# Cross attention: VectorE's late pieces ahead of the first two maxima; causal attention: undivided probabilities turned, output rows scaled by VectorE

## The chip, the cores and the metric

The kernel runs as one program on one core of a Trainium2 chip. The core has five engines that matter here, each with its own instruction stream: TensorE (PE in the rows; its weight loads are PEld), VectorE (DVE), ScalarE (ACT), GpSimd (POOL) and SyncE (SP, which issues the DMA transfers). The metric is the device time of one execution in microseconds; the median of the runs shown is compared.

## The reference

A two-layer decoder block on x (2 sequences of 512 tokens, 128 features, fp32). Each step is a residual, with a layer norm ahead of it. The two steps that the change touches:

```python
# layer 0, cross attention: queries = LN(x), keys/values = LN(ctx) tokens and the latents, 8 heads
sim = jnp.einsum('bhid,bhjd->bhij', q * DH ** -0.5, k)
out = jnp.einsum('bhij,bhjd->bhid', jax.nn.softmax(sim, axis=-1), v)
x = x + out.transpose(0, 2, 1, 3).reshape(b, -1, INNER) @ Wo + bo
# layer 1, causal attention, 8 heads that share one k and one v
scores = jnp.einsum('bhqd,bkd->bhqk', q, k) * scale
probs = jax.nn.softmax(jnp.where(causal, scores, finfo.min), axis=-1)
attn = jnp.einsum('bhqk,bkd->bhqd', probs, v)
x = x + jnp.transpose(attn, (0, 2, 1, 3)).reshape(B, T, H * D) @ Wo
```

Around them stand a linear attention (first), a gated mixture of experts (between the two), a small cross attention and a routed mixture of eight experts (after).

## The kernel before

The work goes in stages on one core: linear attention to 44.9 us, cross attention to 225, the gated network to 276, causal attention to 404.6, the routed experts to 522.2. Heads are numbered in one row: 0 to 15 are the cross attention's (8 of sequence 0, then 8 of sequence 1), 16 to 31 the causal attention's. Every engine has a program of its own, written out by hand, in which one loop runs over the heads; semaphores join them. Nothing is planned at run time. The tables X_LATE, F_ITEMS and D_LATE name, for each head, "late pieces": bits of the stage before or after (a layer norm's statistics "stats", its normalisation "hat", its transposition "turnx", the split into high and low halves "split", keys, weight splits, and near the end the small cross attention E and the router M of sequence 0). Each engine looks up the pieces that it has a part in and runs them at its place in the loop. In D_LATE a head has three such places: start, middle and end.

Scores and queries use a product of high and low halves (three matmuls for one), so most operands exist as a pair, such as q_hi and q_lo with q_lo = q_full - q_hi.

**Cross attention, one head gh.** There are 592 columns of keys (512, then 77, padded), four row tiles of 128 queries, taken in the order of ORDER, and five key chunks. TensorE turns (transposes) the probabilities in chunks 0 and 1 of head gh, computes scores(gh+1, 0), projects head gh-1, runs its late pieces, weighs chunk 0 with the values, turns chunk 2, computes scores 1, weighs chunk 1, turns chunk 3, computes scores 2, turns chunk 4 (77 keys, x_turn, L1514), computes scores 3, weighs chunk 2, computes the queries of gh+2, and weighs chunks 3 and 4. The turn of chunk k waits for pT_lo of chunk k-2, since the two share a bank. ScalarE's order is uT of gh-1, the casts pT_hi 0 and 1, late pieces, exp 0, pT_hi 2, exp 1, pT_hi 3, pT_hi 4, exp 2, exp 3, q_hi. Scores have two banks, so scores 2 wait for exp 0 and scores 3 for exp 1. VectorE's order is x_turned_lo 0 and 1 (pT_lo, L1103), the late pieces named in U_READERS, max_scores 0 and 1 (L1082), all other late pieces, x_turned_lo 2, the reciprocals of row tile 0, max 2, and so on to q_lo. GpSimd divides: normalise (L484) multiplies each row tile of probabilities by rdenom, and the turn waits for it (probs_ready).

**Causal attention, one head gh.** Row tile i has (i+1) x 128 keys. TensorE: d_turn 0 and 1 of gh, scores(gh+1, 0), project(gh-1), start pieces, d_weigh 0, d_turn 2, queries(gh+2), scores 1, weigh 1, turn 3, scores 2, middle pieces, weigh 2, scores 3, end pieces, weigh 3. VectorE: d_turned 1 (a pT copy, L1111), max 0, start pieces, reciprocals 0, max 1, d_query(gh+2) (q_full, L1066), d_turned 3, reciprocals 1, max 2, middle pieces, max 3, d_query_lo(gh+2) (q_lo, L1073), reciprocals 2, end pieces. GpSimd: split_w(gh+3) (L474, L477), start pieces, normalise 0 and 1 of gh+1, middle pieces, normalise 2 and 3, end pieces, one half of a weight split of the last stage (m_split, L488 or L494). All 8 heads of a sequence add into one bank, D_W_BANK (project); after the eighth, x_add puts the bank onto x (L1048). d_turn waits for probs_ready, scores(gh+2, 0) for q_ready.

Of the kernel before, what the change touches and what calls it, by code (L numbers as in the profile page):

```python
# [80 lines left out]
def chunks(first, end):  # L81
# [11 lines left out]
U_READERS = {"tokens", "E_kv", "X_bias", "F_gate"}  # L93
# [6 lines left out]
    ("chunk", 17), ("values", 0), ("queries", 16), ("chunk", 18), ("q_lo", 16), ("chunk", 19), ("queries", 17), ("chunk", 20),  # L100
    ("q_lo", 17), ("chunk", 21), ("scores", 16, 0), ("chunk", 22), ("scores", 16, 1), ("chunk", 23), ("scores", 16, 2), ("scores", 16, 3)]
# [24 lines left out]
def build(nc, t):  # L126

    ctx = ExitStack()
    with ctx:
# [56 lines left out]
        def tiled(ap):  # L186
# [36 lines left out]
        uT = [sb(f"uT{p}", [P, S]) for p in range(2)]  # L223
        neg_max, sums = sb("neg_max", [P, 2, NT]), sb("sums", [P, 2, NT])
# [72 lines left out]
            "s_mm", "max_ready", "exp_done", "denom_ready", "rdenom_ready", "probs_ready"))  # L297
        t_mm, pT_hi_s, pT_lo_s, pT_act, pT_dve, v_mm, u_ready, o_mm = (sem(n) for n in (
# [17 lines left out]
        stored = sem("stored")  # L316

# [13 lines left out]
        class Head:  # L331
# [14 lines left out]
            def sum_groups(self):  # L346

                return [(0, 1), (1, 2), (2, 3), (3, 4)] if self.kind == "X" else [(0, 1), (1, 2), (2, 4)]
# [80 lines left out]
        def _(pool):  # L429
# [48 lines left out]

            def normalise(gh, j):
                hd, i = Head(gh), ORDER[j]  # L480
                part = [first <= j < end for first, end in hd.sum_groups()].index(True)
                pool.wait_ge(rdenom_ready, hd.sum_group0() + part + 1)
                n = S + C if hd.kind == "X" else hd.keys(i)
                g.tensor_scalar(probs[hd.p][:, i, 0:n], probs[hd.p][:, i, 0:n], rdenom[:, hd.p, i:i + 1], 1.0,  # L484
                                ALU.mult, ALU.mult).then_inc(probs_ready, 1)
# [97 lines left out]
            def f_queries(gh):  # L583
                if gh == HEADS:
                    split_w(HEADS + 2)

            do["queries"] = f_queries
            do["scores"] = normalise
            follow(do, F_ITEMS)
            for gh in range(HEADS, 2 * HEADS):  # L590
                more = gh + 1 < 2 * HEADS
                start, middle, end = D_LATE.get(gh, [[], [], []])
                if gh + 3 < 2 * HEADS:
                    split_w(gh + 3)
                follow(do, start)
                if more:
                    normalise(gh + 1, 0)
                if more:
                    normalise(gh + 1, 1)
                follow(do, middle)  # L600
                if more:
                    normalise(gh + 1, 2)
                    normalise(gh + 1, 3)
                follow(do, end)
                m_split(gh - HEADS)
# [250 lines left out]
        def _(dve):  # L856
# [186 lines left out]
            def x_add(kind, b):  # L1043

                bias, _ = W_OF[kind]
                dve.wait_ge(o_mm, (HEADS if kind == "D" else 0) + H * (b + 1))
                dve.wait_ge(x_written[b], bias)
                v.tensor_tensor(x[b][:], tiled(bank[X_W if kind == "X" else D_W_BANK]), x[b][:],  # L1048
                                ALU.add).then_inc(x_written[b], 1)
# [18 lines left out]

            def d_query_lo(gh):

                p = gh % 2
                dve.wait_ge(q_hi_s, gh + 1)
                v.tensor_tensor(q_lo[p][:], q_full[p][:], q_hi[p][:], ALU.subtract).then_inc(q_ready, 1)  # L1073
# [10 lines left out]
            def reciprocals(gh, part):  # L1084
# [6 lines left out]
                if hd.kind == "X":  # L1091
# [4 lines left out]
                    total = denom[:, hd.p, i:i + n]  # L1096
                v.reciprocal(rdenom[:, hd.p, i:i + n], total).then_inc(rdenom_ready, 1)  # L1097
# [141 lines left out]
            for gh in range(HEADS):  # L1239
# [3 lines left out]
                late = X_LATE.get(gh, [])  # L1243
                follow(do, [item for item in late if item[0] in U_READERS])
# [3 lines left out]
                follow(do, [item for item in late if item[0] not in U_READERS])  # L1248
# [15 lines left out]
            def d_scores(gh, j):  # L1264
                max_scores(gh, j)
                if j == 1:
                    reciprocals(gh, 0)
                    reciprocals(gh, 1)
                elif j == NT - 1:
                    reciprocals(gh, 2)  # L1270

            do["queries"], do["q_lo"] = d_query, d_query_lo
            do["scores"] = d_scores
            follow(do, F_ITEMS)
            for gh in range(HEADS, 2 * HEADS):
# [6 lines left out]
                if more:  # L1282
                    reciprocals(gh + 1, 0)
                    max_scores(gh + 1, 1)
# [3 lines left out]
                if more:  # L1288
                    reciprocals(gh + 1, 1)
                    max_scores(gh + 1, 2)  # L1290
# [3 lines left out]
                if gh + 2 < 2 * HEADS:  # L1294
                    d_query_lo(gh + 2)
                if more:
                    reciprocals(gh + 1, 2)
# [25 lines left out]
        def _(pe):  # L1323
# [8 lines left out]

            def tile_of(bk, i, n=P):
                return bank[bk][:, i * n:(i + 1) * n]
# [217 lines left out]
            def d_turn(gh, k):  # L1552
                hd = Head(gh)
                c = hd.chunk(k)
                pe.wait_ge(probs_ready, gh * NT + k + 1)
# [18 lines left out]
            def project(gh):  # L1574
# [4 lines left out]
                if hd.h == 0 and hd.b:  # L1579
                    pe.wait_ge(x_written[0], W_OF[hd.kind][1])  # L1580
                for i in range(NT):
                    last = mm(tile_of(bk, i), uT[hd.p][:, i * P:(i + 1) * P], w[:, hd.h, :], hd.h == 0 and i == 0,
                              hd.h == H - 1)
# [296 lines left out]
```

## Time and profile before

| | |
|---|---|
| median of 3 runs | 523.4 us (522.63, 523.4, 524.25) |
| the profiled execution | 524.01 us, of which the span is 522.2 |
| granted TensorE clock, mean | 0.999 of full speed |
| busy share of the span | PE 94%, PEld 80%, DVE 59%, ACT 54%, POOL 33% |
| chain that ended last, by engine | PE 78%, DVE 12%, ACT 4%, issue 3%, POOL 2%, DMA 1% |
| GpSimd's normalise (L484), all stages | 128 instructions, 82.8 us busy, 153.7 us idle ahead of them |

The span runs from the first to the last instruction of the trace; every row below is in microseconds from its start. A busy time is the time in which at least one instruction of an engine runs, so overlapping instructions count once. In brackets behind a row stands how long the engine idled before it and whose result it then waited for.

### The profile page before, as it was taken

To read this page: it belongs to the slowest core of one execution; us is meant where nothing else is said; L and a number is where in the kernel's file an instruction comes from. 1 tells how busy PE (TensorE), PEld (TensorE's weight loads), DVE (VectorE), ACT (ScalarE), POOL (GpSimd) and SP (SyncE) were. 2 spreads that over 40 slices of the span, in tenths; PEclk is the share of its full clock that TensorE was granted. 3 is DMA by queue.
4 is the path that set the end of the run, shared out by engine and by line. 5 is a ranking of instruction groups with operands and counts; after the bars stand their busy time and mean duration, and the time that the engine had idled before them with its cause. 6 is when DMAs were issued, how large, how long until landed. Compare 5 with 4: busy or idle time off the path is not lost.

```text
span 522.2 us, 8988 instructions
## 1 busy us (share of the span) xinstructions
PE 488.9 (94%) x3156; PEld 416.7 (80%) x3156; DVE 305.7 (59%) x861; ACT 283.0 (54%) x599; POOL 174.3 (33%) x274
## 2 busy tenths in 40 slices
PE   3999998989999899998899999999999899999997
PEld 2787887878888788888787877877767789998996
DVE  4377766776677677743445767676687232643111
ACT  1356565655565666665436565555545456474442
POOL 4133432333533235531503664565564010200000
PEclk9999999999999999999999999999999999999999
DMA  8900000000000003000800000000000000000000
GB/s 221 310 10 1 1 2 1 1 1 2 0 1 1 2 6 87 0 1 13 241 2 0 21 8 16 20 21 21 1 22 2 0 1 2 0 1 21 1 1 21
DMA packets 17585, 14.17 MB, mean 27 GB/s; under 512 B 2915, under 2 KB 14469, under 8 KB 17541
## 3 DMA queue, kind: packets, MB, share of 16 engines
q1 hardware_dynamic: 17541, 13.60, 9.2%
q8 instruction: 26, 0.43, 0.3%
q14 instruction: 18, 0.15, 0.1%
HBM read 13.07 MB, written 0.52 MB: 26 GB/s over the span
## 4 chain that ended last, share of the span: by engine, by line
PE 78%; DVE 12%; ACT 4%; issue 3%; POOL 2%; DMA 1%; DVEq 0%; ACTq 0%; POOLq 0%
PE psum L1325 68%; PE psum L1514 6%; PE psum L1560 3%; DVE neg_max L1082 2%; PE psum L1339 1%; DVE pT_lo L1103 1%; DVE xhat L878 1%; ACT h_full L644 1%; DVE bn L867 1%; POOL rstd L444 1%; ACT L644 1%; DMA x<-x_dram 1%; ACT e_p L669 0%; DVE mv L871 0%; POOL probs L484 0%
## 5 line engine op out<-in xcount | busy, mean ns | idle before, releaser
L484 POOL TENSOR_SCALAR probs<-probs,rdenom 128x589 f32<-128x589 f32 (+4 forms) x128 | 82.8, 651 | 153.7 <-DVE rdenom L1097 153.4
L763 ACT ACTIVATE probs<-psum,neg_max 128x592 f32<-128x592 f32 (+4 forms) x128 | 82.2, 642 | 85.7 <-DVE neg_max L1082 85.5
L1082 DVE TENSOR_REDUCE neg_max<-psum 128x1 f32<-128x592 f32 (+4 forms) x128 | 80.1, 626 | 45.2 <-PE psum L1325 44.9
L1325 PE MATMUL psum<-k_hi,q_hi 128*128 128x296 f32 (+1 forms) x192 | 70.2, 366 | 2.8 <-DVE q_lo L1073 1.9
L644 ACT ACTIVATE h_full<-psum,M_b 128x512 f32<-128x512 f32 x64 | 43.7, 689 | 45.3 <-PE psum L1325 44.5
L1103 DVE TENSOR_TENSOR pT_lo<-psum,pT_hi 128x512 fp32r<-128x512 f32 (+1 forms) x80 | 53.0, 680 | 21.7 <-ACT pT_hi L772 21.7
L1325 PEld LDWEIGHTS psum<-M_w,h_full 128*128 128x128 f32 x512 | 62.1, 192 | 2.7
L1325 PE MATMUL psum<-M_w,h_full 128*128 128x128 f32 x512 | 62.3, 275 | 0.0
L1325 PE MATMUL psum<-k_hi,q_lo 128*128 128x296 f32 (+1 forms) x192 | 58.7, 305 | 0.0
L1325 PE MATMUL psum<-k_lo,q_hi 128*128 128x296 f32 (+1 forms) x192 | 58.6, 305 | 0.0
L1325 PE MATMUL psum<-z_hi,w_hi 128*128 128x512 f32 x120 | 56.0, 466 | 0.9 <-ACT h_full L644 0.8
L772 ACT CAST pT_hi<-psum 128x512 fp32r<-128x512 f32 (+1 forms) x80 | 45.1, 584 | 19.3 <-PE psum L1514 19.3
L1514 PE MATMUL psum<-consts,probs 128*128 128x128 f32 (+1 forms) x320 | 46.5, 275 | 6.3 <-DVE pT_lo L1103 5.9
L1514 PEld LDWEIGHTS psum<-consts,probs 128*128 128x128 f32 (+1 forms) x320 | 38.0, 142 | 15.7 <-DVE pT_lo L1103 8.4
L1325 PE MATMUL psum<-pT,values 128*128 128x128 f32 (+3 forms) x128 | 47.6, 454 | 0.8 <-DVE pT L1111 0.8
L1325 PE MATMUL psum<-z_lo,w_hi 128*128 128x512 f32 x120 | 47.4, 395 | 0.0
L1325 PE MATMUL psum<-z_hi,w_lo 128*128 128x512 f32 x120 | 47.3, 394 | 0.0
L1325 PEld LDWEIGHTS psum<-k_hi,q_hi 128*128 128x128 f32 x192 | 36.3, 189 | 7.4 <-ACT probs L763 4.3
L1309 DVE SCALAR_TENSOR_TENSOR x<-psum,gates,x 128x128 f32<-128x128 f32 x64 | 18.0, 344 | 41.2 <-PE psum L1325 41.1
L1325 PEld LDWEIGHTS psum<-k_lo,q_hi 128*128 128x128 f32 x192 | 36.4, 190 | 2.5
L1325 PEld LDWEIGHTS psum<-k_hi,q_lo 128*128 128x128 f32 x192 | 36.2, 188 | 0.7
L1325 PE MATMUL psum<-pT_hi,tok_hi 128*128 128x512 f32 x64 | 26.7, 417 | 4.7 <-DVE tok_lo L913 1.4
(238 smaller groups left out, 906.1 us busy)
## 6 DMA issues: line engine op xcount, KB each, us to landing
M_w<-M_w_dram SPq DMA_DIRECT2D x8, 256.0 KB, 2.7
F_W1e<-F_W1e_dram SPq DMA_DIRECT2D x4, 256.0 KB, 2.8
F_W2e<-F_W2e_dram SPq DMA_DIRECT2D x4, 256.0 KB, 3.0
x<-x_dram SPq DMA_DIRECT2D x2, 256.0 KB, 3.1
X_WqT<-X_WqT_dram SPq DMA_DIRECT2D x1, 512.0 KB, 7.4
X_WkT<-X_WkvT_dram SPq DMA_DIRECT2D x1, 512.0 KB, 8.9
X_WvT<-X_WkvT_dram SPq DMA_DIRECT2D x1, 512.0 KB, 5.2
X_Wo<-X_Wo_dram SPq DMA_DIRECT2D x1, 512.0 KB, 6.4
```

What stands on the lines that cost most here:

```text
L444: g.tensor_tensor(rstd[:, b], var_eps[:, b], minus_half[:], ALU.pow).then_inc(ln_rstd, 1)
L484: g.tensor_scalar(probs[hd.p][:, i, 0:n], probs[hd.p][:, i, 0:n], rdenom[:, hd.p, i:i + 1], 1.0, ALU.mult, ALU.mult).then_inc(probs_ready, 1)
L644: a.activation(h_full[g % 4][:], src, func, bias=bias).then_inc(h_gelu, 1)
L763: a.activation(dst, src, ACT.Exp, bias=neg_max[:, hd.p, i:i + 1], accum_out=sums[:, hd.p, i:i + 1]).then_inc(exp_done, 1)
L772: a.copy(pT_hi[k][0:n, :], bank[X_T[k % 2]][0:n, :]).then_inc(pT_hi_s, 1)
L867: last = v.bn_stats(bn[:, b, i, :], x[b][:, i, :])
L1082: v.tensor_reduce(neg_max[:, hd.p, i:i + 1], scores, axes, ALU.max, negate=True).then_inc(max_ready, 1)
L1103: v.tensor_tensor(pT_lo[k][0:n, :], bank[X_T[k % 2]][0:n, :], pT_hi[k][0:n, :], ALU.subtract).then_inc(pT_lo_s, 1)
L1309: last = v.scalar_tensor_tensor(x[b][:, i, :], bank[M_Y[u % 2]][:, i * P:(i + 1) * P], gates[b][:, i, e:e + 1], x[b][:, i, :], ALU.mult, A ...
L1325: return nc.tensor.matmul(out, lhsT, rhs, start=start, stop=stop, skip_group_check=True)
L1514: return nc.tensor.transpose(bank[X_T[k % 2]][0:n, i * P:(i + 1) * P], probs[gh % 2][:, i, k * P:k * P + n], ident)
L1560: last = nc.tensor.transpose(bank[D_T[k % 2]][:, i * P:(i + 1) * P], probs[hd.p][:, i, c * P:(c + 1) * P], ident)
```

## The change

In cross attention, VectorE runs all late pieces of a head right behind x_turned_lo 1, in the order of the table, ahead of max 0 and max 1. The set U_READERS goes.

In causal attention the probabilities are no longer divided. d_turn waits for exp_done, and GpSimd's normalise is gone from this stage. In its place every head's projection stands alone in D_W_BANK (project starts the bank afresh for each head), and d_add on VectorE adds it onto x, with each row multiplied by its reciprocal: four scalar_tensor_tensor of 128x128 a head, x = psum * rdenom + x. d_add(gh-1) runs in iteration gh behind max 3; the eighth head of sequence 0 is added where x_add stood (start of head 24), that of sequence 1 at the beginning of the last stage, each with a copy of one column (d_done) that reports x as written. project(gh) waits for d_add(gh-1), by the semaphore d_added. The three groups of reciprocals become one of four rows, which waits for the d_add ahead of it. q_lo of the causal heads moves from VectorE (d_query_lo) to GpSimd (split_q), behind the start pieces; that of heads 16 and 17 too, in the gated network.

```diff
@@ -90,15 +90,14 @@
     12: [("split", "F", 0), ("F_gate", 0)], 14: [("F_split", 0, 0)], 15: [("F_split", 0, 1)]}
-U_READERS = {"tokens", "E_kv", "X_bias", "F_gate"}
 X_FILL = [[("hidden", 0)], [("hidden", 1)], [("chunk", 0)], [("chunk", 1)], [("chunk", 2)]]
...
     ("chunk", 14), ("turnx", "D", 0), ("chunk", 15), ("split", "D", 0), ("chunk", 16), ("keys", "D", 0),
-    ("chunk", 17), ("values", 0), ("queries", 16), ("chunk", 18), ("q_lo", 16), ("chunk", 19), ("queries", 17), ("chunk", 20),
-    ("q_lo", 17), ("chunk", 21), ("scores", 16, 0), ("chunk", 22), ("scores", 16, 1), ("chunk", 23), ("scores", 16, 2), ("scores", 16, 3)]
+    ("chunk", 17), ("values", 0), ("queries", 16), ("chunk", 18), ("chunk", 19), ("queries", 17), ("chunk", 20), ("chunk", 21),
+    ("scores", 16, 0), ("chunk", 22), ("scores", 16, 1), ("chunk", 23), ("scores", 16, 2), ("scores", 16, 3)]
 late_d = late_chain(0)
@@ -345,7 +349,7 @@

-                return [(0, 1), (1, 2), (2, 3), (3, 4)] if self.kind == "X" else [(0, 1), (1, 2), (2, 4)]
+                return [(0, 1), (1, 2), (2, 3), (3, 4)] if self.kind == "X" else [(0, NT)]

@@ -476,12 +480,16 @@

+            def split_q(gh):
+
+                p = gh % 2
+                pool.wait_ge(q_hi_s, gh + 1)
+                g.tensor_tensor(q_lo[p][:], q_full[p][:], q_hi[p][:], ALU.subtract).then_inc(q_ready, 1)
+
             def normalise(gh, j):
                 hd, i = Head(gh), ORDER[j]
-                part = [first <= j < end for first, end in hd.sum_groups()].index(True)
-                pool.wait_ge(rdenom_ready, hd.sum_group0() + part + 1)
-                n = S + C if hd.kind == "X" else hd.keys(i)
-                g.tensor_scalar(probs[hd.p][:, i, 0:n], probs[hd.p][:, i, 0:n], rdenom[:, hd.p, i:i + 1], 1.0,
+                pool.wait_ge(rdenom_ready, hd.sum_group0() + j + 1)
+                g.tensor_scalar(probs[hd.p][:, i, 0:S + C], probs[hd.p][:, i, 0:S + C], rdenom[:, hd.p, i:i + 1], 1.0,
                                 ALU.mult, ALU.mult).then_inc(probs_ready, 1)
@@ -581,26 +589,20 @@
             def f_queries(gh):
+                split_q(gh)
                 if gh == HEADS:
...
             do["queries"] = f_queries
-            do["scores"] = normalise
             follow(do, F_ITEMS)
             for gh in range(HEADS, 2 * HEADS):
-                more = gh + 1 < 2 * HEADS
                 start, middle, end = D_LATE.get(gh, [[], [], []])
...
                 follow(do, start)
-                if more:
-                    normalise(gh + 1, 0)
-                if more:
-                    normalise(gh + 1, 1)
+                if gh + 2 < 2 * HEADS:
+                    split_q(gh + 2)
                 follow(do, middle)
-                if more:
-                    normalise(gh + 1, 2)
-                    normalise(gh + 1, 3)
                 follow(do, end)
@@ -1042,11 +1044,29 @@

+                if kind == "D":
+                    return d_add(HEADS + H * (b + 1) - 1)
                 bias, _ = W_OF[kind]
-                dve.wait_ge(o_mm, (HEADS if kind == "D" else 0) + H * (b + 1))
+                dve.wait_ge(o_mm, H * (b + 1))
                 dve.wait_ge(x_written[b], bias)
-                v.tensor_tensor(x[b][:], tiled(bank[X_W if kind == "X" else D_W_BANK]), x[b][:],
-                                ALU.add).then_inc(x_written[b], 1)
+                v.tensor_tensor(x[b][:], tiled(bank[X_W]), x[b][:], ALU.add).then_inc(x_written[b], 1)
+
+            def d_add(gh):
+
+                hd = Head(gh)
+                dve.wait_ge(o_mm, gh + 1)
+                dve.wait_ge(rdenom_ready, hd.sum_group0() + 1)
+                if hd.h == 0:
+                    dve.wait_ge(x_written[hd.b], W_F)
+                else:
+                    dve.wait_ge(d_added, gh - HEADS)
+                for i in range(NT):
+                    last = v.scalar_tensor_tensor(x[hd.b][:, i, :], tile_of(D_W_BANK, i), rdenom[:, hd.p, i:i + 1],
+                                                  x[hd.b][:, i, :], ALU.mult, ALU.add)
+                last.then_inc(d_added, 1)
+                if hd.h == H - 1:
+                    dve.wait_ge(d_added, gh - HEADS + 1)
+                    v.tensor_copy(d_done[:, hd.b:hd.b + 1], x[hd.b][:, 0, 0:1]).then_inc(x_written[hd.b], 1)

@@ -1065,12 +1085,6 @@
                                        ALU.add).then_inc(q_first, 1)
-
-            def d_query_lo(gh):
-
-                p = gh % 2
-                dve.wait_ge(q_hi_s, gh + 1)
-                v.tensor_tensor(q_lo[p][:], q_full[p][:], q_hi[p][:], ALU.subtract).then_inc(q_ready, 1)

@@ -1094,6 +1108,8 @@
                     total = denom[:, hd.p, i:i + n]
+                elif gh >= HEADS + 2:
+                    dve.wait_ge(d_added, gh - HEADS - 1)
                 v.reciprocal(rdenom[:, hd.p, i:i + n], total).then_inc(rdenom_ready, 1)
@@ -1240,12 +1256,10 @@
                 x_turned_lo(gh, 1)
-                late = X_LATE.get(gh, [])
-                follow(do, [item for item in late if item[0] in U_READERS])
+                follow(do, X_LATE.get(gh, []))
                 if more:
...
                     max_scores(gh + 1, 1)
-                follow(do, [item for item in late if item[0] not in U_READERS])
                 x_turned_lo(gh, 2)
@@ -1263,13 +1277,10 @@
                 max_scores(gh, j)
-                if j == 1:
+                if j == NT - 1:
                     reciprocals(gh, 0)
-                    reciprocals(gh, 1)
-                elif j == NT - 1:
-                    reciprocals(gh, 2)
-
-            do["queries"], do["q_lo"] = d_query, d_query_lo
+
+            do["queries"] = d_query
             do["scores"] = d_scores
@@ -1280,21 +1291,19 @@
                 if more:
-                    reciprocals(gh + 1, 0)
                     max_scores(gh + 1, 1)
...
                 if more:
-                    reciprocals(gh + 1, 1)
                     max_scores(gh + 1, 2)
...
                     max_scores(gh + 1, 3)
-                if gh + 2 < 2 * HEADS:
-                    d_query_lo(gh + 2)
+                if gh % H:
+                    d_add(gh - 1)
                 if more:
-                    reciprocals(gh + 1, 2)
+                    reciprocals(gh + 1, 0)
                 follow(do, end)
@@ -1552,7 +1558,7 @@
                 c = hd.chunk(k)
-                pe.wait_ge(probs_ready, gh * NT + k + 1)
+                pe.wait_ge(exp_done, gh * NT + k + 1)
                 n = 2 * (gh - HEADS) + k // 2
@@ -1576,11 +1582,14 @@
                 pe.wait_ge(u_ready, gh + 1)
-                if hd.h == 0 and hd.b:
-                    pe.wait_ge(x_written[0], W_OF[hd.kind][1])
-                for i in range(NT):
-                    last = mm(tile_of(bk, i), uT[hd.p][:, i * P:(i + 1) * P], w[:, hd.h, :], hd.h == 0 and i == 0,
-                              hd.h == H - 1)
+                if hd.kind == "D":
+                    if gh > HEADS:
+                        pe.wait_ge(d_added, gh - HEADS)
+                elif hd.h == 0 and hd.b:
+                    pe.wait_ge(x_written[0], W_X)
+                for i in range(NT):
+                    last = mm(tile_of(bk, i), uT[hd.p][:, i * P:(i + 1) * P], w[:, hd.h, :],
+                              i == 0 and (hd.kind == "D" or hd.h == 0), hd.kind == "D" or hd.h == H - 1)
                 last.then_inc(o_mm, 1)
```

## Rows read from the trace of the kernel before

**Rows 1.** Busy time by stage: window, length, busy us (count) by engine, clock, DMA

```profile
44.90:225.00 180.10, 168.91 (x1093) 147.08 (x1093) 129.65 (x320) 109.88 (x235) 69.74 (x105) 1.00 0.03 8
225.00:276.00 51.00, 47.85 (x317) 42.56 (x316) 22.15 (x56) 25.90 (x40) 12.91 (x15) 1.00 0.23 66
276.00:404.60 128.60, 124.79 (x779) 97.39 (x777) 92.74 (x262) 71.63 (x206) 71.70 (x117) 1.00 0.04 13
```

**Rows 2.** TensorE's waits, cross attention: us in total, times, longest

```profile
PE psum L1514 <- DVE pT_lo L1103: 5.9, 9, 1.4
```

**Rows 3.** TensorE's waits, causal attention

```profile
PE psum L1325 <- DVE q_lo L1073: 1.9, 3, 1.0
```

**Rows 4.** Timeline, TensorE, "hat" head: start, duration, line, tiles, [idle before <- releaser]

```profile
62.45 0.38 PE L1325 MATMUL psum<-k_hi,q_hi 128*128 128x296 f32 x1
...
63.08 0.30 PE L1325 MATMUL psum<-k_lo,q_hi 128*128 128x296 f32 x1
63.22 0.29 PE L1325 MATMUL psum<-k_hi,q_lo 128*128 128x296 f32 x1
64.06 0.66 PE L1514 MATMUL psum<-consts,probs 128*77 128x128 f32 x4 [0.55 <-DVE pT_lo L1103]
```

**Rows 5.** Timeline, VectorE, the same head

```profile
59.67 0.77 DVE L1082 TENSOR_REDUCE neg_max<-psum 128x1 f32<-128x592 f32 x1
61.61 0.78 DVE L1082 TENSOR_REDUCE neg_max<-psum 128x1 f32<-128x592 f32 x1 [1.17 <-PE psum L1325]
62.30 1.11 DVE L878 TENSOR_SCALAR xhat<-x,mv,rstd 128x128 f32<-128x128 f32 x4
63.31 0.69 DVE L1103 TENSOR_TENSOR pT_lo<-psum,pT_hi 128x512 fp32r<-128x512 f32 x1
```

**Rows 6.** Timeline, ScalarE, the same head

```profile
60.47 0.76 ACT L763 ACTIVATE probs<-psum,neg_max 128x592 f32<-128x592 f32 x1 [1.55 <-DVE neg_max L1082]
...
61.22 0.58 ACT L772 CAST pT_hi<-psum 128x512 fp32r<-128x512 f32 x1
```

**Rows 7.** Timeline: VectorE in head 3, TensorE in head 12

```profile
84.70 0.69 DVE L913 TENSOR_TENSOR tok_lo<-psum,tok_hi 128x512 fp32r<-128x512 f32 x1 [0.97 <-ACT tok_hi L632]
...
192.81 0.50 PE L1325 MATMUL psum<-pT_hi,tok_hi 128*128 128x512 f32 x1 [0.26 <-DVE f_lg L918]
```

**Rows 8.** Groups of causal attention, VectorE, GpSimd: count | busy us, mean ns

```profile
L1073 DVE TENSOR_TENSOR q_lo<-q_full,q_hi 128x512 fp32r<-128x512 f32 x14 | 9.6, 682 | 0.0
...
L494 POOL TENSOR_TENSOR w_lo<-M_w,w_hi 128x512 fp32r<-128x512 f32 x8 | 10.2, 1275 | 0.1
```

**Rows 9.** Group of the last stage, VectorE

```profile
L1309 DVE SCALAR_TENSOR_TENSOR x<-psum,gates,x 128x128 f32<-128x128 f32 x64 | 18.0, 344 | 41.2 <-PE psum L1325 41.1
```

**Rows 10.** Timeline, a steady causal head: ScalarE, VectorE, TensorE

```profile
307.62 0.62 ACT L778 CAST q_hi<-q_full 128x512 fp32r<-128x512 f32 x1
...
308.98 0.68 DVE L1073 TENSOR_TENSOR q_lo<-q_full,q_hi 128x512 fp32r<-128x512 f32 x1
...
309.81 0.47 PE L1325 MATMUL psum<-k_hi,q_hi 128*128 128x512 f32 x1
...
310.65 0.78 PE L1325 MATMUL psum<-D_Wo,uT 128*128 128x128 f32 x5
```

**Rows 11.** Timeline, causal head with "stats": ScalarE, VectorE, TensorE

```profile
345.76 0.62 ACT L778 CAST q_hi<-q_full 128x512 fp32r<-128x512 f32 x1
...
347.83 0.26 DVE L1082 TENSOR_REDUCE neg_max<-psum 128x1 f32<-128x128 f32 x1
...
348.83 0.47 PE L1325 MATMUL psum<-k_hi,q_hi 128*128 128x512 f32 x1 [0.71 <-DVE q_lo L1073]
```

**Rows 12.** Timeline, VectorE, start of the last stage

```profile
417.04 0.69 DVE L1054 TENSOR_TENSOR x<-psum,x 128x512 f32<-128x512 f32 x1 [4.02 <-PE psum L1325]
```

**Rows 13.** Timeline, GpSimd, the same operation in two causal heads

```profile
290.58 0.19 POOL L442 TENSOR_SCALAR var_eps<-mv 128x4 f32<-128x4 f32 x1 [0.25 <-DVE mv L871]
...
348.00 0.74 POOL L442 TENSOR_SCALAR var_eps<-mv 128x4 f32<-128x4 f32 x1 [0.92 <-DVE mv L871]
```

More of the change, by code:

```diff
@@ L223, in build @@
         uT = [sb(f"uT{p}", [P, S]) for p in range(2)]
+        d_done = sb("d_done", [P, B])
         neg_max, sums = sb("neg_max", [P, 2, NT]), sb("sums", [P, 2, NT])
@@ L297, in build @@
             "s_mm", "max_ready", "exp_done", "denom_ready", "rdenom_ready", "probs_ready"))
+        d_added = sem("d_added")
         t_mm, pT_hi_s, pT_lo_s, pT_act, pT_dve, v_mm, u_ready, o_mm = (sem(n) for n in (
@@ L316, in build, with tile_of @@
         stored = sem("stored")
+        def tile_of(bk, i, n=P):
+            return bank[bk][:, i * n:(i + 1) * n]
         def ln_index(stage, b):
@@ L1331, in mm3 @@
                 return mm(out, l_lo, r_hi, False, stop)
-            def tile_of(bk, i, n=P):
-                return bank[bk][:, i * n:(i + 1) * n]
             def turnx(stage, b):
```

## The prediction

> **What bounds the kernel now.** I read the busy time by stage first, then TensorE's waits by stage, then single heads on the timeline. By stage [rows 1], TensorE is busy 168.91 of 180.10 us in cross attention, 47.85 of 51.00 in the gated network and 124.79 of 128.60 in causal attention: it is the bound, and the change leaves its work as it is. So an edit can only give back time in which TensorE stands. In cross attention that is mostly one wait: the fifth turn of the probabilities (128x77 tiles, L1514) waits for VectorE's pT_lo nine times, 5.9 us in all, 1.4 at most [rows 2]. In causal attention it is q_lo, 3 times, 1.9 us [rows 3]; GpSimd's division is not among TensorE's waits there, so taking it away gives nothing by itself: GpSimd's 71.70 us [rows 1] lie beside a full TensorE.
>
> **Part 1: late pieces ahead of the two maxima (cross attention).** Nothing is added or removed; a piece goes from behind max 1 to ahead of max 0. Take the head with the piece "hat". TensorE's last score matmul starts at 63.22, its spacing is 0.14 (63.08 to 63.22), so the turn could start at 63.36; it starts at 64.06 [rows 4]: 0.70 lost (the row shows 0.55, as the matmul before it was still draining). VectorE shows why [rows 5]: max 0 at 59.67, 1.17 idle for the next scores, max 1 at 61.61, the piece at 62.30, and only at 63.31 pT_lo. The idle 1.17 is where the piece can go. Its step is 63.31 - 62.30 = 1.01.
>
> What is late next is the other branch. Max 0 comes 1.01 later, and with it ScalarE's exp 0 and the cast pT_hi behind it [rows 6]. From max 0 to the turn this chain takes: 59.67 to 60.47 (exp starts) 0.80, to 61.22 (cast starts) 0.75, cast 0.58, a hop of 0.05, pT_lo to turn 64.06 - 63.31 = 0.75; 2.93 in all. TensorE itself goes from 59.67 to 63.36, 3.69. The slack is 0.76, and a piece with a step d costs d - 0.76 after the change against d - 0.31 now (1.01 - 0.70). Each piece longer than 0.76 gives 0.45, whatever its length. Six of the nine waits of [rows 2] are such: stats, hat, limits, stats, hat and a weight split, each of them between hat's 0.55 and the 1.4 of "limits": 6 x 0.45 = 2.7. The short pieces, "keys" and an x add (steps under 0.76, at most 0.36 lost by each now, drain included), vanish: 0.64. In head 3 a split of z goes ahead of tok_lo, where VectorE idles 0.97 [rows 7]; a split's two operations make a step of about 1.06, so 0.09 is left and 0.74 goes: 0.65. Head 12 loses: its split of z now stands ahead of the gate logits, for which TensorE already waits 0.26 [rows 7]: a split's step (1.06, less the little idle there) for the wait it leaves behind, about 0.95 - 0.75: 0.2 lost. For scores 2, which wait for exp 0, and the queries, which wait for exp 2, I take 0.2 off. Sum: 2.7 + 0.64 + 0.65 - 0.2 - 0.2 = 3.6 us. Bounds: 5.9 if every wait goes; 0 if exp 0's delay passes straight on.
>
> **Part 2: causal attention, by engine.** *GpSimd* loses four divisions per head and takes q_lo, a 128x512 subtraction; the nearest row is its own subtraction of that shape, 1275 ns, against 682 on VectorE [rows 8]. *VectorE* loses q_lo (14 x 0.682), two of three reciprocals, and gains four scaled adds per head; the nearest row is the same form in the last stage: 64 in 18.0 us, four in 1.12 [rows 9]. That is +1.12 - 0.61 - 0.2, about +0.3 per head on an engine that is busy 92.74 of 128.60 [rows 1]. What counts is two deadlines of TensorE, in a steady head [rows 10].
>
> First, scores(gh+2, 0) wait for q_lo. ScalarE ends q_hi at 307.62 + 0.62 = 308.24, VectorE gets to q_lo at 308.98, behind its maxima, and the scores start at 309.81 in order. On GpSimd: 308.24 + 0.03 to 0.09 (a hop; max 0's end to exp 0 in [rows 5, 6] shows 0.03) + 1.27 + 0.15 (q_lo's end to scores, 309.66 to 309.81) = 309.69 to 309.75, and up to 309.83 if the hops or the subtraction run a little longer. So the slower engine arrives just in time, since it starts 0.65 sooner: 0 to 0.07 late per head, 0 to 1 us over 14 heads. I take 0.4. GpSimd's queue is then split_w, start piece, split_q, middle piece, w1's split; a start piece (var_eps at 290.58 in [rows 13] opens one) waits for nothing later than max 0 and is done before q_hi.
>
> Second, project(gh) overwrites the one bank D_W_BANK and now waits for d_add(gh-1). The add starts where q_lo started, 308.98, and ends at 310.1, or 310.2 with its hop; project starts at 310.65: slack 0.45. Behind that wait all of TensorE's next head is queued, so what is over 0.45 is paid in full. On VectorE the add and the reciprocal's new wait for it stand ahead of the next head's pT copy and max 0, which still fit by about 0.1 to 0.2. GpSimd's wait for q_hi has only w1's splits behind it, which are needed a stage later. The turns wait for exp in place of the division, an earlier event.
>
> By the Trainium skill, "GPSIMD Engine Reference", section 4.1 Engine selection, a two-input elementwise operation is about 2x slower on GpSimd and belongs on VectorE. The trace agrees on the price: 1275 / 682 = 1.87 [rows 8]. By rule alone q_lo on GpSimd costs each head 1.275 - 0.682 = 0.59, or 14 x 0.59 = 8.3 us in all, a result near 527; it is counted in the third rival, since on VectorE q_lo begins 0.74 after q_hi has ended [rows 10], and that time is free on GpSimd.
>
> Where it helps are the heads in which a late piece stands ahead of q_lo on VectorE. In one, ScalarE ends q_hi at 345.76 + 0.62 = 346.38, yet the scores start at 348.83, 0.71 of it shown as a wait for q_lo [rows 11]. On GpSimd they could start at 346.38 + 1.51 = 347.89. But then max 3, at 347.83 + 0.26, is late next: d_add runs from 348.09 to 349.2, and project, now at about 349.68 (348.83 plus the 0.85 that four score matmuls take, 309.81 to 310.65), starts at 349.2: 0.48 back. A second such head (wait 1.00 [rows 3]) gives as much, the third (0.20) about 0.3. The router's chain near the end gets a d_add ahead of it, but loses GpSimd's divisions beside it; I take 0 for the two, between +0.6 (a d_add less one subtraction) and -0.6. Sum: 0.5 + 0.5 + 0.3 - 0.4 = 0.9 us. Bounds: 2.5 if the waits for q_lo go whole and the chain gains, -2 if each head pays 0.15 on top.
>
> Costed at nothing: the two q_lo issued in the gated network (GpSimd is busy 12.91 of 51.00 us there, and TensorE has three weight chunks in between); the last head's d_add in place of the last add of x, since VectorE's next step waits for TensorE 4.02 us ahead of 417.04 [rows 12] (without that cover, 0.7); the tiny copy that reports it.
>
> **A port.** GpSimd's var_eps, a 128x4 operation, took 0.74 at 348.00 beside VectorE's q_lo, and 0.19 at 290.58 [rows 13]; so VectorE can hold up GpSimd by 0.55. The new d_add runs beside split_q. By the Trainium skill, "SBUF — State Buffer", section Who interferes with whom, a VectorE instruction with two SBUF inputs contends with a GpSimd one that reads SBUF, one with at most one such input does not. q_lo had two; d_add reads PSUM and one SBUF tile, so by that rule it costs nothing, and no row here shows that form beside GpSimd. In the sum I take nothing, because half of split_q is over when d_add starts, and 0.55 per head is the far end.
>
> **Sum.** The profiled execution took 524.01 us (span 522.2 and 1.8 around it), 0.6 above the median of 523.4. 524.01 - 3.6 - 0.9 = 519.5; as a median 518.9.
>
> **Rivals.** (1) Cross attention gives nothing: exp 0, 1 us later, holds up scores 2 as much as pT_lo held up the turn. Against it: exp 0 ends at 60.47 + 0.76 = 61.23, scores 2 start at 62.45 [rows 4], 1.22 later, so only "limits" (1.4 + 0.15 of drain + 0.31 = 1.86) passes the slack. 523.4 - 0.9 = 522.5, no measurable change. (2) Project waits for d_add in each head: if the hops are longer than 0.45, say 0.15 over, 14 x 0.15 = 2.1: 521.0. (3) Slower: GpSimd's q_lo comes late in every causal head, because VectorE's d_add holds up split_q as q_lo held up var_eps, or because its 0.59 is not covered: 0.55 x 14 = 7.7, 518.9 + 7.7 = 526.6. It decides from 0.32 per head on (4.5 / 14): above that the gains are gone. For it: the slack is zero, so any delay is paid in full. Against it: d_add has one SBUF input, and starts at 308.98, when split_q has half of its 1.27 behind it. (4) All these waits go: 523.4 - 5.9 - 1.9 + 0.4 = 516.0, which needs max 3 and exp 0 to be late nowhere.
>
> **Chances.** Forecast 0.60, rival 1 0.15, rival 2 0.10, rival 3 0.09, rival 4 0.06. About 0.3% (1.6 us) is what a measurement of this kernel tells from no change: faster by more 0.60 + 0.10 + 0.06 = 0.76, within it 0.15, slower 0.09. The range, 516.2 to 523.0, takes in the forecast's unknowns and rivals 1 and 2; rivals 3 and 4 are left out.
>
> **What would show it.** In the hat head the turn's wait shrinks from 0.55 to about 0.1 and max 0 starts a microsecond later; TensorE's wait for pT_lo in cross attention falls from 5.9 to 2 or 3 us. In causal attention q_lo stands on GpSimd at 1.27 and scores start within 0.1 of it; the 1.9 us of waits for q_lo shrink, and no wait for x (d_add) appears ahead of project. I am wrong if scores 2 wait for exp 0, if split_q takes 1.8 us or project waits in each head.

## The result, and the profile after

| | before | after |
|---|---|---|
| median of four runs, us | 523.83 (522.63 to 524.7) | 516.61 (516.36 to 517.37) |
| ratio, 95% interval | | 0.9866 (0.9842 to 0.9890) |
| profiled execution (its span), us | 524.01 (522.2) | 516.37 (514.6) |

The changed kernel is 7.2 us faster, where 4.5 was forecast: the direction is as predicted, the time lies within the range (516.2 to 523.0) but near its lower end, and the gain is larger.

Busy time by stage after the change, as in [rows 1] (same columns; the stages begin and end at the same TensorE instructions):

```profile
43.34:219.74 176.40, 168.81 (x1092) 147.15 (x1093) 130.60 (x320) 109.11 (x235) 69.56 (x105) 1.00 0.03 8
219.74:270.70 50.96, 47.62 (x317) 42.44 (x316) 21.38 (x54) 25.81 (x40) 15.59 (x18) 1.00 0.24 66
270.70:397.03 126.33, 123.83 (x779) 97.21 (x778) 93.83 (x272) 71.88 (x206) 52.73 (x67) 1.00 0.05 14
```

TensorE's busy time is the same to within 1 us in each stage; the lengths are not. Cross attention goes from 180.10 to 176.40, the network from 51.00 to 50.96, causal attention from 128.60 to 126.33. That is 3.7 and 2.3 us, 6.0 together. The profiles differ by 1.6 more in the first stage, ahead of everything that was changed; the last section tells of it. VectorE's busy time in the causal stage rises by 1.1 and GpSimd's falls by 19.0, as the edit says.

TensorE's waits after, first all those of cross attention that differ from before, then of causal attention three that concern the change (us in total, times, longest):

```profile
PE psum L1334 <- DVE f_lg L920: 1.2, 1, 1.2
...
PE psum L1334 <- ACT probs L765: 0.9, 2, 0.5
```

```profile
PE psum L1334 <- ACT uT L795: 0.9, 2, 0.7
PE psum L1334 <- DVE x L1064: 0.9, 2, 0.5
...
PE psum L1334 <- DVE pT L1127: 0.3, 1, 0.3
```

The wait for pT_lo [rows 2] is gone from the list, where 2 or 3 us were expected to stay, and a wait for exp 0 (probs) of 0.9 in two heads and a longer one for the gate logits (0.3 before, 1.2 now) stand in its place. In causal attention the waits for q_lo [rows 3] are gone; uT and d_add's x are now late last. The wait for pT behind the router's chain was 0.8 before and is 0.3 now.

The hat head after (VectorE, ScalarE, TensorE), for [rows 4 to 6]:

```profile
57.60 1.11 DVE L880 TENSOR_SCALAR xhat<-x,mv,rstd 128x128 f32<-128x128 f32 x4
58.62 1.69 DVE L1096 TENSOR_REDUCE neg_max<-psum 128x1 f32<-128x592 f32 x2
60.77 0.69 DVE L1119 TENSOR_TENSOR pT_lo<-psum,pT_hi 128x512 fp32r<-128x512 f32 x1 [0.47 <-ACT pT_hi L774]
...
60.16 0.58 ACT L774 CAST pT_hi<-psum 128x512 fp32r<-128x512 f32 x1
...
61.14 0.29 PE L1334 MATMUL psum<-k_hi,q_lo 128*128 128x296 f32 x1
61.52 0.66 PE L1520 MATMUL psum<-consts,probs 128*77 128x128 f32 x4
```

The piece runs at 57.60, both maxima follow without a pause (58.62, two in 1.69), and VectorE now idles 0.47 ahead of pT_lo, for the cast that comes from exp 0. The last score matmul starts at 61.14, the turn at 61.52: 0.38 apart where it was 0.84, and 0.14 would be free of any wait. So 0.24 is still lost, where the prediction had 1.01 - 0.76 = 0.25. The list of waits does not show it, since the matmul before the turn is still drawn as busy until 61.43.

A steady causal head, before (TensorE's last turn and scores(gh+2, 0)) and after (ScalarE, GpSimd, VectorE, TensorE), for [rows 10]:

```profile
309.49 0.49 PE L1560 MATMUL psum<-consts,probs 128*128 128x128 f32 x3
309.81 0.47 PE L1325 MATMUL psum<-k_hi,q_hi 128*128 128x512 f32 x1
```

```profile
302.14 0.62 ACT L780 CAST q_hi<-q_full 128x512 fp32r<-128x512 f32 x1
...
302.84 1.27 POOL L487 TENSOR_TENSOR q_lo<-q_full,q_hi 128x512 fp32r<-128x512 f32 x1 [4.50 <-ACT q_hi L780]
...
303.50 1.12 DVE L1064 SCALAR_TENSOR_TENSOR x<-psum,rdenom,x 128x128 f32<-128x128 f32 x4
...
304.01 0.49 PE L1566 MATMUL psum<-consts,probs 128*128 128x128 f32 x3
304.26 0.47 PE L1334 MATMUL psum<-k_hi,q_hi 128*128 128x512 f32 x1
...
305.10 0.66 PE L1334 MATMUL psum<-D_Wo,uT 128*128 128x128 f32 x4
```

GpSimd's q_lo takes 1.27 as its neighbour w_lo did, with d_add beside it from 303.50 on. It ends at 304.11, and the scores start 0.15 later, at 304.26, 0.25 behind the turn; before, that distance was 0.32.

### The profile page after: what moved, and what is told of

Same layout as the page of the kernel before. It is cut to its first block, busy times and chain, and to the rows that moved or that the text cites. A ratio compares the mean times of both kernels' runs of the same rounds, so it can differ in the third digit from the quotient of the medians.

```text
span 514.6 us, 8998 instructions
## 1 busy us (share of the span) xinstructions
PE 486.1 (94%) x3156; PEld 415.7 (81%) x3156; DVE 308.8 (60%) x877; ACT 282.2 (55%) x599; POOL 157.8 (31%) x226
## 2 busy tenths in 40 slices
DMA packets 17586, 14.18 MB, mean 28 GB/s; under 512 B 2915, under 2 KB 14469, under 8 KB 17541
## 4 chain that ended last, share of the span: by engine, by line
PE 77%; DVE 11%; ACT 6%; issue 3%; POOL 2%; DMA 1%; DVEq 0%; ACTq 0%; POOLq 0%
PE psum L1334 66%; PE psum L1520 6%; DVE pT_lo L1119 3%; PE psum L1566 3%; DVE neg_max L1096 2%; ACT pT_hi L774 1%; PE psum L1345 1%; DVE xhat L880 1%; ACT h_full L646 1%; DVE bn L869 1%; ACT probs L765 1%; DVE x L1064 1%; POOL rstd L448 1%; ACT L646 1%; DMA x<-x_dram 1%
## 5 line engine op out<-in xcount | busy, mean ns | idle before, releaser
L492 POOL TENSOR_SCALAR probs<-probs,rdenom 128x589 f32<-128x589 f32 x64 | 48.8, 762 | 99.3 <-DVE rdenom L1113 99.3
L487 POOL TENSOR_TENSOR q_lo<-q_full,q_hi 128x512 fp32r<-128x512 f32 x16 | 20.3, 1271 | 72.8 <-ACT q_hi L780 72.8
```

Source lines behind the costliest of these rows:

```text
L487: g.tensor_tensor(q_lo[p][:], q_full[p][:], q_hi[p][:], ALU.subtract).then_inc(q_ready, 1)
L492: g.tensor_scalar(probs[hd.p][:, i, 0:S + C], probs[hd.p][:, i, 0:S + C], rdenom[:, hd.p, i:i + 1], 1.0, ALU.mult, ALU.mult).then_inc(prob ...
```

## Experiments

All times are medians beside runs of the kernel before on the same chip: 523.58 for the first four, 523.83 for the other four. The changed kernel's 516.61 is from the comparison above. The gains by head are differences of start times of the same TensorE instruction in two traces.

**The cross attention's part alone.**

```diff
-                late = X_LATE.get(gh, [])
-                follow(do, [item for item in late if item[0] in U_READERS])
+                follow(do, X_LATE.get(gh, []))
                 if more:
                     max_scores(gh + 1, 0)
                     max_scores(gh + 1, 1)
-                follow(do, [item for item in late if item[0] not in U_READERS])
```

> The kernel before with the cross attention's part alone: all late pieces of VectorE ahead of max 0; causal attention as before. Theory (the piece fills part of the time in which the turn waited, head by head as the two traces show: 0.53, 0.45, 0.73, 0.42, 0.51, 0.27, 0.53, 0.43, -0.19, 0.02): 3.7 us faster than before, ratio 0.993. Rival (the cross attention's gain in the trace is partly the causal part's, since GpSimd's queue crosses the stages): 2 us or less.

Measured 519.62 us, ratio 0.9911 (0.9888 to 0.9935): 4.0 us faster. In heads 0, 1, 3, 4, 5, 8, 9, 10, 12 and 14 the trace gives 0.53, 0.46, 0.75, 0.43, 0.51, 0.26, 0.54, 0.45, -0.16 and 0.01, the changed kernel's numbers within 0.03. The part stands by itself, and the rival falls.

**The causal part alone.** This is the changed kernel with those lines as before.

> The changed kernel with VectorE's order in cross attention as before; only the causal part is changed. Theory (the traces' causal stage, start to start: 2.3 us): 2.3 us faster than before, ratio 0.9956, and the two parts add up to the whole. Rival (the 1.5 us by which the first stage's matmuls differ between the two profiles belong to the change): the two parts alone add up to 6.0 or less while the whole is 7.5 faster in every run.

Measured 521.06, ratio 0.9942 (0.9918 to 0.9965): 2.5 us faster, 2.3 by the trace's causal stage. The two parts add up to 6.5 by the medians and 6.0 by the traces. The interval of the whole, 5.8 to 8.3 us, holds both sums, so no interplay of the two is needed to explain it.

**The pieces between the two maxima.**

```diff
-                follow(do, X_LATE.get(gh, []))
+                late = X_LATE.get(gh, [])
+                follow(do, [item for item in late if item[0] in U_READERS])
                 if more:
                     max_scores(gh + 1, 0)
+                follow(do, [item for item in late if item[0] not in U_READERS])
+                if more:
                     max_scores(gh + 1, 1)
```

(and the set U_READERS is back)

> The changed kernel with the late pieces between max 0 and max 1 instead of ahead of both, except for the four that TensorE reads at once (tokens, E_kv, X_bias, F_gate), which stay ahead of max 0. Theory (VectorE idles 1.17 us between the two maxima; a piece of up to 1.17 + 0.31 = 1.48 is free there, and exp 0 is not late): what is left of the turn's wait goes in all heads but that of limits (1.86, 0.4 left), and head 12's gate logits come in time: 3.0 + 0.9 - 0.4 = 3.5 us faster than the changed kernel, about 9.5 to 10.5 faster than before, ratio 0.981. Rival (the turn hangs on exp 0 and the cast and not on VectorE's order): no faster than the changed kernel by more than 0.5 us.

Measured 512.86, ratio 0.9785 (0.9760 to 0.9811): 10.7 us faster than before and 3.75 faster than the changed kernel (4.3 by the traces' cross attention), where 3.5 was expected. The hat head in this kernel (VectorE, TensorE):

```profile
57.88 0.77 DVE L1097 TENSOR_REDUCE neg_max<-psum 128x1 f32<-128x592 f32 x1
58.56 1.11 DVE L881 TENSOR_SCALAR xhat<-x,mv,rstd 128x128 f32<-128x128 f32 x4
59.82 0.77 DVE L1097 TENSOR_REDUCE neg_max<-psum 128x1 f32<-128x592 f32 x1 [0.15 <-PE psum L1338]
60.51 0.68 DVE L1120 TENSOR_TENSOR pT_lo<-psum,pT_hi 128x512 fp32r<-128x512 f32 x1
...
61.44 0.29 PE L1338 MATMUL psum<-k_hi,q_lo 128*128 128x296 f32 x1
61.57 0.60 PE L1524 MATMUL psum<-consts,probs 128*77 128x128 f32 x4
```

The piece fills the idle 1.17 between the maxima down to 0.15, exp 0 is not late, pT_lo follows max 1 at once, and the turn starts 0.13 behind the last score matmul: no wait is left in this head. The rival falls. Against the changed kernel, head 12 gives 0.94 (its gate logits come in time again), limits 0.80 and the weight split in head 14 0.92, all by the start of the fifth turn. No other version that ran is clearly faster; it beats both kernels.

**q_lo back on VectorE, d_add kept.**

```diff
                 if more:
                     max_scores(gh + 1, 3)
+                if gh + 2 < 2 * HEADS:
+                    d_query_lo(gh + 2)
                 if gh % H:
                     d_add(gh - 1)
```

(and split_q is left out of GpSimd's causal loop)

> The changed kernel with q_lo of heads 18 to 31 back on VectorE, behind max 3 and ahead of d_add; GpSimd does neither q_lo nor division there. Theory (the causal gain is q_lo's place: on GpSimd it starts as q_hi ends): the three heads with late pieces lose 1.0 us, the steady heads 0.06 each, and d_add, 0.61 later, makes project late by 0.12 in some 12 heads: 3 us slower than the changed kernel, about 3 to 4 us faster than before. Rival (the gain comes from GpSimd's divisions being gone): within 0.5 us of the changed kernel.

Measured 522.90, ratio 0.9984 (0.9969 to 0.9999): 6.3 us slower than the changed kernel. The rival falls. With q_lo on VectorE the causal part does not only lose its gain, it costs: this kernel is 3.3 us slower than the cross attention's part alone (519.62), and its causal stage is 3.3 longer than before in the trace, where the changed kernel's is 2.3 shorter. The theory's size was short by a factor of two. The trace (5.6 us in the causal stage against the changed kernel) shows two reasons. In a steady head the add and its wait (VectorE, then TensorE's last score matmul and project):

```profile
307.00 1.12 DVE L1062 SCALAR_TENSOR_TENSOR x<-psum,rdenom,x 128x128 f32<-128x128 f32 x4
...
308.00 0.23 PE L1339 MATMUL psum<-causal_bf,ident_bf 128*128 128x128 bf16 x1
308.26 1.13 PE L1339 MATMUL psum<-D_Wo,uT 128*128 128x128 f32 x8
```

The add starts at 307.00 and ends at 308.12, project starts 0.14 later. So project is late by 0.19 to 0.21 more than the scores, where 0.12 was expected; with the 0.06 to 0.1 by which the scores are late, that makes 0.26 to 0.31 in each steady head instead of 0.18. And in the second causal head (GpSimd, VectorE, TensorE):

```profile
290.09 1.04 POOL L496 TENSOR_TENSOR w_hi<-M_w,consts 128x512 fp32r<-128x512 f32 x1
...
290.14 1.54 DVE L1090 TENSOR_TENSOR q_lo<-q_full,q_hi 128x512 fp32r<-128x512 f32 x1
...
291.82 0.47 PE L1339 MATMUL psum<-k_hi,q_hi 128*128 128x512 f32 x1 [0.69 <-DVE q_lo L1090]
```

q_lo takes 1.54 instead of 0.68, beside a weight split on GpSimd that used to wait behind the divisions. TensorE stands 0.69 for it, and another 0.9 goes near the end, where a layer norm's piece comes late.

**No division at all, then also q_lo on GpSimd.** The first is the kernel before, without normalise in the causal stage and with d_turn waiting for exp_done, so the rows there stay undivided. The second has, besides, split_q in GpSimd's loop in place of VectorE's q_lo.

> The kernel before with GpSimd's division left out in causal attention (d_turn waits for exp) and nothing in its place: the rows of the causal attention are not divided at all. Theory (TensorE never waited for the division; the gain is q_lo's place): within 0.5 us of before, or up to 1 us slower, since GpSimd's weight splits move to where VectorE's q_lo runs, which took 1.54 us beside one in the run with q_lo back on VectorE. Rival (the division itself was the price): 2 us or more faster than before.

Measured 524.56, ratio 1.0009 (0.9995 to 1.0022). Taking GpSimd's work away gives nothing. Behind the first stage the trace is even 1.7 us longer: 1.0 in the network, where a layer norm's piece comes late, and 0.7 in the causal stage, about as much as one q_lo loses that now runs beside a weight split (GpSimd, VectorE, TensorE):

```profile
293.69 1.04 POOL L488 TENSOR_TENSOR w_hi<-M_w,consts 128x512 fp32r<-128x512 f32 x1
...
293.73 1.55 DVE L1065 TENSOR_TENSOR q_lo<-q_full,q_hi 128x512 fp32r<-128x512 f32 x1
...
295.43 0.47 PE L1317 MATMUL psum<-k_hi,q_hi 128*128 128x512 f32 x1 [0.70 <-DVE q_lo L1065]
```

> As the run without the division, and q_lo of heads 18 to 31 on GpSimd; no scaled add takes the division's place, and the rows of the causal attention are not divided. Theory (q_lo's place is the gain, d_add takes a little of it back where project waits for x, 0.9 us in the changed kernel's trace): 3 us faster than before, 0.5 to 1 more than the causal part alone with its d_add. Rival (the single add per head gains something of its own): no faster than the causal part alone, 2.5.

Measured 519.80, ratio 0.9916 (0.9899 to 0.9932): 4.0 us faster by the median, 3.0 by the trace behind the first stage. So moving q_lo from one engine to the other is worth 4.8 us here by the medians (524.56 to 519.80) and 3.8 by the traces' causal stage; the two profiles differ by another 0.8 in the network, ahead of the q_lo that were moved, and why is not shown. Either is more than the whole gain of the causal part: with d_add and its single reciprocal in addition (the causal part alone) the gain is 2.5 by the median, 2.3 by the trace. The add and what comes with it thus cost 0.7 (trace) to 1.5 us (median).

**q_lo in two instructions.**

```diff
-                g.tensor_tensor(q_lo[p][:], q_full[p][:], q_hi[p][:], ALU.subtract).then_inc(q_ready, 1)
+                for lo, hi, s in ((S - P, S, q_first_lo), (0, S - P, q_ready)):
+                    g.tensor_tensor(q_lo[p][:, lo:hi], q_full[p][:, lo:hi], q_hi[p][:, lo:hi],
+                                    ALU.subtract).then_inc(s, 1)
```

> The changed kernel with GpSimd's q_lo in two instructions for the causal heads: the 128 columns of the row tile that scores 0 read, with a semaphore of their own, then the other 384. Theory (q_lo is the last releaser of scores 0 in the steady heads too, although the trace shows no wait): scores 0 start up to 0.05 to 0.1 earlier in some 11 heads: 0.5 to 1 us faster than the changed kernel. Rival (TensorE is in order there, the match of q_lo's end and the start is chance): no difference, 0.2 at most.

Measured 516.96, ratio 0.9862 (0.9842 to 0.9883): no difference from the changed kernel's 516.61. GpSimd, then TensorE's last turn and the scores in the same steady head:

```profile
303.89 1.42 POOL L488 TENSOR_TENSOR q_lo<-q_full,q_hi 128x128 fp32r<-128x128 f32 x2 [4.34 <-ACT q_hi L782]
...
305.06 0.49 PE L1571 MATMUL psum<-consts,probs 128*128 128x128 f32 x3
305.31 0.48 PE L1336 MATMUL psum<-k_hi,q_hi 128*128 128x512 f32 x1
```

The first part of q_lo is there early, and the scores still start 0.25 behind the turn, as after the change. The first part ends at 304.35, 0.96 ahead of the scores. So 0.25 is TensorE's own pace, GpSimd's whole q_lo meets it exactly, and in the steady heads the rival holds. The causal stage of the trace is 0.8 us shorter all the same, 0.67 of it in one late head (see e_rsum below). The medians do not show this.

**Both: the pieces between the maxima and q_lo in two instructions.**

> The changed kernel with the late pieces between max 0 and max 1 (as in the run that did so) and q_lo in two instructions. Theory: the gains add, 3.7 and 0.5 to 1 us: 511.9 to 512.4, about 11.5 us faster than before. Rival (the earlier scores meet the wait for d_add or uT and give the gain back): as with the late pieces alone, 512.9.

Measured 512.87, ratio 0.9782 (0.9763 to 0.9801), against 512.86 without the split. The time is the rival's, its mechanism is not: in the steady heads no scores start earlier, so there is nothing to give back. The causal stage of this trace, too, is 0.7 us shorter than without the split. Whether the split gains that in other executions stays open; the two profiles also differ by 0.8 in the first stage, the other way.

## Why the prediction was right or wrong

**Cross attention: 3.6 forecast, 3.7 in the trace.** By the prediction's law (a piece with a step d costs d - 0.31 before and d - 0.76 after), which the gains bear out in head after head, six long pieces were to give 0.45 each. Five gave 0.53, 0.45, 0.51, 0.53 and 0.43; keys gave 0.42 (at most 0.36 said), x add 0.27 (0.28), head 3 0.73 (0.65), head 12 lost 0.19 (0.2). For limits the 0.51 is a sum of two: scores 2 start 0.74 later, as they wait for exp 0, and the turn's wait shrinks by 1.25. One term failed, the weight split in head 14, which gave 0.02. Its operation f_g on VectorE before, then after with GpSimd's operation beside it and the scores that waited:

```profile
218.12 0.29 DVE L931 TENSOR_SCALAR f_g<-f_e,f_ers,f_1a 128x2 f32<-128x2 f32 x1
```

```profile
209.65 1.30 POOL L502 TENSOR_TENSOR w_lo<-F_W1e,w_hi 128x512 fp32r<-128x512 f32 x1
...
210.17 0.81 DVE L933 TENSOR_SCALAR f_g<-f_e,f_ers,f_1a 128x2 f32<-128x2 f32 x1
...
213.38 0.40 PE L1334 MATMUL psum<-k_hi,q_hi 128*128 128x296 f32 x1 [0.38 <-ACT probs L765]
```

Moved two microseconds forward, the piece met GpSimd's w_lo and f_g took 0.81 instead of 0.29, so the piece grew to 1.7, and scores 2 waited for exp 0 (0.54 by the start times, which eats the turn's 0.56). The 0.2 that I had taken off for such waits covers half of it. In the run with the pieces between the maxima f_g takes 0.29 again and exp 0 does not come late.

**Causal attention: 0.9 forecast, 2.3 in the trace.** The two heads with statistics were to give 0.5 each: 0.57 and 0.46. In the first, uT was late next and not d_add, which in that head (the first of a sequence) has no place behind max 3; that was misread, and that the size fits all the same is chance. In the second d_add it was, 0.33 of wait. Three terms were mis-sized:

- The steady heads. I took q_lo on GpSimd to come 0 to 0.07 late and put 0.4 us on it. They gave 0.05 to 0.1 each, 0.8 in all. The failed step is "the scores start at 309.81 in order": no wait was shown, but the distance from the turn was 0.32 where TensorE's own pace is 0.25, as the split q_lo showed. q_lo on VectorE was late by 0.07 before: in every steady head the scores started 0.14 or 0.15 behind its end. So the 1.51 us path that I computed for GpSimd, called just in time, was an improvement.
- The router's chain: 0 taken (between +0.6 and -0.6), 0.45 gained. Two of its operations before, with GpSimd's operation beside the second, and the same two after:

```profile
400.50 0.32 DVE L1014 TENSOR_TENSOR m_ew<-m_lp 128x16 f32<-128x16 f32 x1
400.76 1.04 POOL L488 TENSOR_TENSOR w_hi<-M_w,consts 128x512 fp32r<-128x512 f32 x1
400.85 0.98 DVE L1015 SCALAR_TENSOR_TENSOR m_rl<-m_ew,m_lg 128x16 f32<-128x16 f32 x1
```

```profile
393.90 0.17 DVE L1016 TENSOR_TENSOR m_ew<-m_lp 128x16 f32<-128x16 f32 x1
394.11 0.17 DVE L1017 SCALAR_TENSOR_TENSOR m_rl<-m_ew,m_lg 128x16 f32<-128x16 f32 x1
```

  0.32 and 0.98 beside GpSimd, 0.17 each without: 0.96 back, and 0.1 more in the operations ahead of them, against 0.6 by which the chain starts later behind max 3. That 0.6 is as written, but not as "a d_add less one subtraction", which is 1.12 - 0.68 = 0.44.
- The head with the small attention's norm: 0.3 expected, 0 gained. GpSimd's q_lo, VectorE's e_rsum (0.25 before) and project after the change:

```profile
366.10 1.27 POOL L487 TENSOR_TENSOR q_lo<-q_full,q_hi 128x512 fp32r<-128x512 f32 x1 [5.24 <-ACT q_hi L780]
...
366.41 0.97 DVE L965 TENSOR_TENSOR e_rsum<-e_rsum 128x4 f32<-128x4 f32 x1
...
369.95 1.13 PE L1334 MATMUL psum<-D_Wo,uT 128*128 128x128 f32 x8 [0.54 <-DVE x L1064]
```

  e_rsum took 0.97 beside q_lo; max 3 and d_add come later for it, and project waits 0.54 for x. In the run with q_lo in two instructions it took 0.16:

```profile
367.50 0.16 DVE L967 TENSOR_TENSOR e_rsum<-e_rsum 128x4 f32<-128x4 f32 x1
```

  There project does not wait for x in this head, and the head is 0.67 shorter.

**The rivals.** Rival 1 (nothing in cross attention) fell with the first run, though its sign did show: scores 2 wait for exp 0 in two heads, limits and the weight split of head 14, where the prediction had limits alone. Rival 2 (project waits in each head) did not come: 0.9 us in two heads. Rival 3 (q_lo on GpSimd late in each head) did not come: q_lo takes 1.27 in the causal heads beside d_add. What speaks for its mechanism is the reverse case, VectorE's q_lo beside GpSimd's splits at 1.54. By the Trainium skill, "SBUF — State Buffer", section Who interferes with whom, a VectorE instruction with two SBUF inputs contends with a GpSimd one that reads SBUF, and one with at most one such input, outside the modes that use two ports, does not; the traces agree, with 1.54 against 0.68 for q_lo and 1.12 for the four d_add steps of a head, with GpSimd beside them or without. The prediction left out the words on the modes, and they may matter: f_g, with one tensor and two scalars per row from SBUF, took 0.81 beside GpSimd; which mode it ran in no trace shows. The rule of the Trainium skill that a two-input elementwise operation belongs on VectorE ("GPSIMD Engine Reference", section 4.1 Engine selection) holds for the price, 1.27 against 0.68, and gives the wrong sign for the time here: the move to GpSimd is worth 3 us or more. Rival 4 (all these waits go, 516.0) lies nearer to the measured 516.61 than the forecast does, but not by its mechanism. The waits for pT_lo and q_lo did leave the list, yet exp 0, the gate logits, uT and x came late instead, and the gain that the forecast lacked came from steady heads and a router's chain that rival 4 does not have.

**The sum.** 6.0 of the 7.2 us are accounted for head by head, against 4.5 forecast: 1.4 were missed in the causal part, 0.1 in the other. The other 1.2 is not placed in any head; it lies within the scatter of which the last section tells, and what it is due to is not shown.

## What to carry to other kernels

Before an operation is put ahead of a chain, look for a hole that the engine has anyway: the same pieces, 1.17 us of idle time further on, gave 3.7 us more. An operation may go to an engine that takes twice as long if that engine can start it when its input is ready; count from the input's end to the consumer, not by duration. And compare the distance of two neighbouring instructions with the shortest one that any trace shows: a producer that is late by less than the pipeline's overlap leaves no wait in the list, but costs its 0.07 us each time.

## What the runs showed of the hardware

**When the matmuls reach full pace at the start.** The same two matmuls of the first stage, before and after the change; nothing ahead of them differs:

```profile
13.18 1.91 PE L1325 MATMUL psum<-xT,A_wqkvT 128*128 128x512 f32 x2
```

```profile
12.89 1.02 PE L1334 MATMUL psum<-xT,A_wqkvT 128*128 128x512 f32 x2
```

The stretch in the profile of before (length; busy us of the engines; then the granted clock, here 1.00):

```profile
12.00:14.00 2.00, 2.00 (x5) 1.25 (x4) 0.50 (x1) 0.31 (x1) 0.00 (x0) 1.00 1.04 280
```

Two 128x512 matmuls took 1.91 in one profile and 1.02 in the other, 0.85 and 0.43 from start to start, which is the ratio of TensorE's two levels, 1.2 and 2.4 GHz; the view says 1.00 for both. That is no measurement: the trace's first record of a granted clock (1.00) begins at 15.84 before and at 12.60 after, which is where the matmuls reach full pace, and the view counts a stretch without a record as 1.00. TensorE had been idle up to 7.8 us and, in both, worked from 9.6 on without a pause. A matmul soon after these started at 14.18 in the profile of the changed kernel, 15.74 before, and between 14.45 and 15.73 in the eight experiments, whatever their code. Over the ten profiles it starts the later, the later that first record begins. So up to 1.6 us of a comparison of two profiles of this kernel is the moment at which that happens; it is a likely cause of the scatter of the runs, but that was not tried by itself.

**A small VectorE operation can wait for a whole GpSimd one.** f_g (128x2) took 0.81 for 0.29, e_rsum (128x4) 0.97 for 0.16 to 0.25, m_rl (128x16) 0.98 for 0.17, each beside a GpSimd operation of 1.0 to 1.3 us that had started before it. Each of these long ones ends 0.02 to 0.03 behind that operation: f_g at 210.98, GpSimd's w_lo at 210.95. Which late piece meets which GpSimd operation moved with the order of the pieces.
